# The run-out of a pipelined attention stage in another order, on eight cores

## The edit

1. The last two pairs' transposed scores (14 and 15) are made before the products with the values of quads 4 and 5, not between and behind them.
2. Batch 0's output projection goes to two PSUM banks, one for each tile of 128 tokens, and its residual and the statistics of its layer norm are taken by tile.
3. The first gate product waits for xt_h ahead of its products with xt_h, and for xt_l only ahead of those with xt_l.
4. ScalarE copies quad 4's output after the last exp, not ahead of the last two.

```diff
@@ -142,6 +142,7 @@
         MAXIMA_BANK = 7
         PV_BANK = QUADS * (6,) + (0, 1, 7, 2)
         FIRST_OUT_BANK = 6
+        FIRST_PROJECTED_BANK = (6, 1)
         LAST_OUT_BANK = (4, 5)
         FLAG_BANK = 3
         GU_BANK = (0, 1, 3, 7)
@@ -153,7 +154,7 @@
 
         def way_out(b, t):
 
-            return bank(FIRST_OUT_BANK)[:, DK * P * t:DK * P * (t + 1)] if b == 0 else bank(LAST_OUT_BANK[t])[:, 0:DK * P]
+            return bank((FIRST_PROJECTED_BANK, LAST_OUT_BANK)[b][t])[:, 0:DK * P]
 
 
         x_loaded, ctx_loaded = per_batch(sem, "x_loaded"), per_batch(sem, "ctx_loaded")
@@ -474,14 +475,6 @@
                 nc.vector.tensor_tensor(x1[:, tile, :], way_out(b, t), x1[:, tile, :], ALU.add).then_inc(res_done, 1)
                 dve.wait_ge(res_done, tile + 1)
 
-            def first_residual():
-                tiles = x1[:, 0:NT, :].rearrange("p t d -> p (t d)")
-                dve.wait_ge(wo_ready, NT)
-                dve.wait_ge(bo_added, NT)
-                nc.vector.tensor_tensor(tiles, bank(FIRST_OUT_BANK), tiles, ALU.add).then_inc(res_done, NT)
-                dve.wait_ge(res_done, NT)
-                stats_of(NB, 0)
-
             def residual_and_stats(b):
                 for t in range(NT):
                     residual_attn(b, t)
@@ -538,7 +531,7 @@
                 if s == 2:
                     second_q_low()
             largest_down()
-            first_residual()
+            residual_and_stats(0)
             flag_weights()
             for t in range(NT):
                 normalise_second(0, t)
@@ -674,12 +667,12 @@
                     exp_pair(s - LAG)
                 if s == STEPS:
                     copy_max(s - 1)
-                    copy_pv(QUADS)
                 if s == 1:
                     second_q_high()
                 if s == 2:
                     v_copy(1)
             exp_pair(STEPS - 1)
+            copy_pv(QUADS)
             copy_pv(QUADS + 1)
             act.wait_ge(xt2_ready, NT)
             nc.scalar.activation(xt_h[0][:].rearrange("p k t -> p (k t)"), bank(FIRST_OUT_BANK),
@@ -822,19 +815,23 @@
 
             def scores(s):
 
-                maxima, pair = s < STEPS, LAG <= s < STEPS + LAG
                 for e in range(2):
-                    if maxima:
-                        max_ready(s, e)
-                    if pair and e == 0:
+                    max_ready(s, e)
+                    if s >= LAG and e == 0:
                         pair_ready(s - LAG)
                     for h in range(NT):
-                        if maxima:
-                            score_max(s, e, h)
-                        if pair:
+                        score_max(s, e, h)
+                        if s >= LAG:
                             score_pair(s - LAG, 1 - e, h)
-                if 0 < s <= STEPS:
+                if s > 0:
                     transpose_max(s - 1)
+
+            def last_scores(s):
+
+                pair_ready(s)
+                for e in reversed(range(2)):
+                    for h in range(NT):
+                        score_pair(s, e, h)
 
             def weigh_values(n, k):
 
@@ -845,8 +842,10 @@
                         pe.wait_ge(v_copied, NB)
                     elif n < QUADS:
                         pe.wait_ge(pv_copied, n)
-                    elif n < QUADS + 2:
+                    elif n == QUADS:
                         pe.wait_ge(reduced_max, 2 * STEPS)
+                    elif n == QUADS + 1:
+                        pe.wait_ge(res_done, NT)
                     elif n == QUADS + 2:
                         pe.wait_ge(max_copied, STEPS)
                     else:
@@ -890,6 +889,8 @@
             def project_o(b, t):
                 pe.wait_ge(ot_copied, NT * b + t + 1)
                 pe.wait_ge(w_loaded["o"], 16)
+                if b == 0 and t > 0:
+                    pe.wait_ge(reduced_max, 2 * STEPS)
                 for k in range(DK):
                     last = nc.tensor.matmul(way_out(b, t), ot[b][:, k, P * t:P * (t + 1)], w_f["o"][:, k, :],
                                             start=(k == 0), stop=(k == DK - 1))
@@ -905,10 +906,8 @@
             def gate_up(b, f, split):
                 i = FT * b + f
                 psum = GU_BANK[i % len(GU_BANK)]
-                if f == 0:
-                    pe.wait_ge(xt2_lo, NT * (b + 1))
-                    if not split:
-                        pe.wait_ge(xt_full, b + 1)
+                if f == 0 and not split:
+                    pe.wait_ge(xt_full, b + 1)
                 if i == 0:
                     pe.wait_ge(pv_copied, QUADS + 1)
                 elif i == 1:
@@ -920,6 +919,8 @@
                 for n in range(2):
                     terms = [(w16[n], xt_h[b]), (w16[n], xt_l[b])] if split else [(w32[n], xt[b])]
                     for m, (w, v) in enumerate(terms):
+                        if f == 0 and n == 0 and split:
+                            pe.wait_ge((xt2_hi, xt2_lo)[m], NT * (b + 1))
                         for k in range(DK):
                             last = nc.tensor.matmul(bank(psum)[:, N * n:N * (n + 1)], w[:, k, P * f:P * (f + 1)], v[:, k, :],
                                                     start=(m + k == 0), stop=(m == len(terms) - 1 and k == DK - 1))
@@ -987,7 +988,7 @@
                     if f >= DOWN_LAG:
                         down(1, range(NT), (f - DOWN_LAG,), split)
 
-            for s in range(END):
+            for s in range(STEPS):
                 scores(s)
                 if s == 0:
                     project_q(1, 0)
@@ -1004,19 +1005,25 @@
                 if s == OUT_STEP:
                     for t in range(NT):
                         transpose_o(0, t)
-                if 0 <= s - PROJECT_STEP < NT:
-                    project_o(0, s - PROJECT_STEP)
-                for n in range(NB * QUADS - 2):
+                if s == PROJECT_STEP:
+                    project_o(0, 0)
+                for n in range(QUADS):
                     for k in range(NT):
                         if s == weigh_step(n, k):
                             weigh_values(n, k)
-            count_flags()
-            for k in range(NT):
-                weigh_values(NB * QUADS - 2, k)
-            for t in range(NT):
-                transpose_second(0, t)
-            for k in range(NT):
-                weigh_values(NB * QUADS - 1, k)
+            last_scores(STEPS - 3)
+            transpose_max(STEPS - 1)
+            project_o(0, 1)
+            last_scores(STEPS - 2)
+            last_scores(STEPS - 1)
+            for n in range(QUADS, 2 * QUADS):
+                if n == 2 * QUADS - 2:
+                    count_flags()
+                if n == 2 * QUADS - 1:
+                    for t in range(NT):
+                        transpose_second(0, t)
+                for k in range(NT):
+                    weigh_values(n, k)
 
             pe.wait_ge(flag_set, 1)
             large = pe.value_load(w_large[0:1, 0:1], min_val=0, max_val=P)
```

## The program it belongs to

```python
x = x + attention(layernorm(x), ctx)      # 16 heads of 16, softmax over 256 context rows
x = x + swiglu(layernorm(x))              # gate and up: 256 -> 768, silu(gate) * up, down: 768 -> 256

scores = einsum('bhnd,bhmd->bhnm', Q, K) * SCALE
attn = softmax(scores, axis=-1)
out = einsum('bhnm,bhmd->bhnd', attn, V).transpose(...).reshape(b, n, h * d)
return out @ Wo + bo
```

## Baseline

| | |
|---|---|
| device time, 3 runs | 77.75 us median, 77.47 to 77.75 |
| the profiled execution | 78.05 us |
| its span, slowest core | 76.0 us (eight cores: 74.2 to 76.0) |
| TensorE matmul busy | 67.4 us, 89% of the span |
| VectorE, ScalarE, GpSimd busy | 50.5, 40.8, 28.7 us |
| chain of waits by engine | PE 60%, DVE 22%, issue 4%, ACT 4% |
| granted TensorE clock, slowest core | 1.000 |

### One profiled run, no edit

One profiled execution on the slowest core, in us unless ns is written; L12 is line 12 of the kernel. 1 busy time (PEld: TensorE's weight loads), 2 busy tenths in 40 slices (PEclk: granted clock), 3 DMA queues, 4 the chain that ended last, 5 costly groups with the idle time before them and its releaser, 6 DMA issues.

```text
span 76.0 us, 1569 instructions; the slowest of 8 cores (74.2 to 76.0 us)
## 1 busy us (share of the span) xinstructions
PE 67.4 (89%) x587; PEld 44.8 (59%) x587; DVE 50.5 (66%) x114; ACT 40.8 (54%) x80; POOL 28.7 (38%) x39
## 2 busy tenths in 40 slices
PE   1999999999997899999998999979999899999700
PEld 1999968565453434335444553539888588888200
DVE  4565028669679798988999969453588842685710
ACT  0620062551538987888677867695562653456200
POOL 5959000300400059999999902100084451000000
PEclk9999999999999999999999999999999999999999
DMA  0989932533549803994000000000000000040022
GB/s 0 265 169 267 312 124 71 165 96 101 191 33 133 255 2 36 140 183 67 0 4 0 9 0 0 0 0 0 9 0 0 0 0 0 0 138 9 0 75 72
DMA packets 5944, 5.56 MB, mean 73 GB/s; under 512 B 560, under 2 KB 5168, under 8 KB 5936
## 3 DMA queue, kind: packets, MB, share of 16 engines
q1 hardware_dynamic: 3744, 3.41, 15.0%
q0 software_dynamic: 1328, 1.18, 12.0%
q10 hardware_dynamic: 864, 0.85, 4.3%
HBM read 4.52 MB, written 0.52 MB: 66 GB/s over the span
## 4 chain that ended last, share of the span: by engine, by line
PE 60%; DVE 22%; issue 4%; ACT 4%; POOL 2%; ACTq 2%; DVEq 0%; POOLq 0%
PE banks L924 11%; PE banks L946 9%; DVE neg_max L425 9%; PE banks L782 8%; PE banks L855 7%; PE banks L938 6%; PE banks L894 3%; PE banks L796 3%; PE banks L727 3%; DVE largest L441 2%; PE banks L762 2%; ACTq L213 2%; DVE stats L361 2%; DVE xn L386 2%; PE banks L799 1%
## 5 line engine op out<-in xcount | busy, mean ns | idle before, releaser
L425 DVE TENSOR_REDUCE neg_max<-banks 128x2 f16<-128x512 f32 x32 | 20.6, 691 | 3.1 <-PE banks L782 3.0
L614 ACT ACTIVATE probs<-banks 128x1024 f32<-128x1024 f32 x16 | 16.3, 1019 | 0.5 <-PE banks L817 0.5
L782 PE MATMUL banks<-k_stack,q_stack 64*128 64x256 f16 x64 | 10.9, 274 | 1.3 <-DVE neg_max L425 0.6
L817 PE MATMUL banks<-q_aug,k_stack 64*128 64x256 f16 x64 | 10.5, 274 | 0.0
L924 PE MATMUL banks<-xt_h,w 128*128 128x256 f16 x48 | 9.2, 273 | 0.5 <-DVE xt_l L467 0.5
L855 PE MATMUL banks<-probs,v_pad 128*32 128x256 f32 x128 | 9.2, 387 | 0.0
L924 PE MATMUL banks<-xt_l,w 128*128 128x256 f16 x48 | 9.2, 273 | 0.0
L608 ACT ACTIVATE q_aug<-banks 128x256 f16<-128x256 f32 x16 | 6.1, 384 | 5.5 <-PE banks L799 5.3
L782 PEld LDWEIGHTS banks<-k_stack,q_stack 64*128 64x128 f16 x64 | 3.6, 94 | 9.1 <-DVE neg_max L425 7.5
L946 PE MATMUL banks<-ident 128*128 128x128 f32 x34 | 7.0, 399 | 1.7 <-POOL ones L271 1.7
L639 ACT ACTIVATE probs<-banks 128x256 f32<-128x256 f32 x12 | 4.6, 384 | 6.7 <-PE banks L924 5.6
(11 more groups left out here) (84 smaller groups left out, 107.3 us busy)
## 6 DMA issues: line engine op xcount, KB each, us to landing
x<-in_x SPq DMA_DIRECT2D x2, 256.0 KB, 5.2
out<-x SPq DMA_DIRECT2D x4, 128.0 KB, 2.3
w<-in_wg POOLq DMA_DIRECT2D x1, 384.0 KB, 6.9
w<-in_wu POOLq DMA_DIRECT2D x1, 384.0 KB, 6.3
w<-in_wd POOLq DMA_DIRECT2D x1, 384.0 KB, 7.5
ctx_f<-in_ctx_t ACTq DMA_DIRECT2D x2, 128.0 KB, 5.4
wq_f<-in_wq SPq DMA_DIRECT2D x1, 256.0 KB, 5.6
wv_f<-in_wv SPq DMA_DIRECT2D x1, 256.0 KB, 8.7
```

The costliest lines, as they stand in the source:

```text
L425: nc.vector.tensor_reduce(neg_max[s % NEG_MAXES][:, :, HALF * e], bank(MAX_BANK[e]).rearrange("q (h k) -> q h k", h=NT), AXX, ALU.max, neg ...
L614: nc.scalar.activation(probs[b][:, p].rearrange("k e j q -> k e (j q)"), banks[:, first:first + 2, :], ACT.Exp).then_inc(pair_exp, 1)
L782: last = nc.tensor.matmul(bank(MAX_BANK[e])[:, N * h:N * (h + 1)], q_stack[b][half(e), column(b, p), P * h:P * (h + 1)], k_stack[b][half(e ...
L817: last = nc.tensor.matmul(bank(SCORE_BANK[s % 2] + e)[:, N * k:N * (k + 1)], k_stack[b][half(e), column(b, p), P * k:P * (k + 1)], q_aug[s ...
```

## Measured

Run time went down by 1.2%.

| | before | changed |
|---|---|---|
| device time, median of 4 runs | 77.72 us (77.47 to 77.75) | 76.81 us (76.42 to 77.05) |
| ratio, with its 95% interval | | 0.9878 (0.985 to 0.9907) |
| span of the slowest core in the profile | 76.0 us | 74.9 us |
| second projection to first transposes of batch 1 (TensorE, slowest core) | 8.09 us | 7.25 us |

The kernel became 0.9 us faster, 1.2%. The last line of the table is the stretch in which the two orders differ, taken between two marks that both kernels have: the start of batch 0's second output projection and the start of batch 1's transposes between the first two gate products (43.76 to 51.85 us before, 43.65 to 50.90 us after). On all eight cores it takes 8.08 to 8.09 us before and 7.23 to 7.25 us after.

The account below looks back on a forecast made before the run. TensorE was taken as nearly full between the last maxima and the first gate product; 0.22 us from the closed flag gap plus 0.22 us of hidden work, 0.44 us, gave 77.3 us, 8 times in 10 between 76.9 and 77.75 us.

Parts of the forecast that it names:

- two terms: Ahead of the first gate product: 0.22 us from the closed flag gap and 0.22 us from work hidden behind making xt_l.
- The first residual starts while the second tile is being projected: Batch 0's residual starts before 44.94 us; statistics and flags come about half a microsecond earlier, closing the 0.2 us flag-count gap.
- The first products with xt_h run while VectorE still makes xt_l: At the first gate product, two products with xt_h, about 0.22 us, are hidden while xt_l is made until near 50.7 us.
- The new order adds and removes no matrix product, it only moves them.: On TensorE between the last maxima and the first gate product: products are only moved; no gain of its own was booked.
- The new order could win 0.76 us at most: Ceiling on the gain ahead of the first gate product, of which 0.44 us was forecast; the rest stays waiting for xt_l.
- the two gaps: TensorE's idle time: 0.16 us ahead of the flag count and 0.54 us ahead of the first gate product.
- Pair 15's scores arrive when their maximum is just copied: Early scores: pair 15 needs its copied maximum near 45.0 us, TensorE arrives near 45.1 us, so the risk is small.
- if ScalarE held them up, 77.9 us: ScalarE's exp of pair 13 delays pair 15's scores and all value products by 0.3 to 0.5 us, giving 77.9 us.

## Afterwards

### Why the prediction was wrong

The prediction was 77.3 us, from 0.44 us of gain in two terms, with 76.9 us as the low end. Measured were 76.81 us, 0.91 us less than before and below that low end. **The direction and both terms were right; a third term was left out, and it is the largest single piece of the gain. From the second output projection of batch 0 to the first transposes of batch 1 TensorE takes 0.84 us less. 0.37 us of that is TensorE spending less on changes between ways of splitting its array, and 0.47 us are the two terms forecast. The first part counts only because batch 0's residual, flags and norm now come earlier too.** With the order of scores and value products undone and all else changed, the kernel took 77.26 us beside 76.81 us, and that stretch 7.62 us beside 7.25; with that order alone in the kernel before, it took 77.90 us beside 77.79 us, and the stretch 8.09 us as before.

Point by point:

- *The first residual starts while the second tile is being projected; the flags come about half a microsecond earlier, and the gap of about 0.2 us ahead of the flag count closes.* Right. The flags' last instruction ended at 47.61 us before and at 46.88 us after (0.62 us earlier, counted from the second projection), and the gap is gone. Without the new order this part shortened the way from the second projection to the transposes of batch 0's norm from 5.01 to 4.75 us, 0.26 us.
- *The first products with xt_h run while VectorE still makes xt_l, worth 0.22 us.* Right in size: from the first wait for xt_l to the next work it is 0.67 us, where it was 0.88 us, in every kernel that has the new waits. This rests on the traces; no run had these waits alone. The two together were forecast at 0.44 us and are 0.47 us in the kernel with the order undone. Its time, 77.26 us, is what was predicted for the whole change.
- *"The new order adds and removes no matrix product, it only moves them."* This is the step that failed: the forecast took from it that TensorE's own time stays the same, and put the effect of the order on it at nothing. It read TensorE as nearly full because the rows show no gap between groups, and in the rows a change of split leaves none. The number of products did stay the same (587), but their time did not. A group of 16 value products between two groups of scores took 1.01 us from start to start, and two such groups in one piece took 1.75 us. Two groups of 4 scores took 0.65 us, and one of 8 took 0.55 us.
- *The new order could win 0.76 us at most*, the two gaps. Wrong for the same reason: TensorE won 0.84 us in this stretch (8.09 to 7.25 us on the slowest cores), more than all its idle time there, since busy time fell too. The gain of this stretch arrives at the end: behind it, TensorE waits once more, for 0.3 us, in both kernels, and on the eight cores the rest of the span takes 23.6 to 24.2 us before and 23.6 to 24.0 us after. The remaining 0.07 us of the 0.91 us in device time are inside the interval of the measurement and not explained.
- *Pair 15's scores arrive when their maximum is just copied; if ScalarE held them up, 77.9 us.* This did not happen: the scores of pairs 14 and 15 follow each other without a gap, 8 products in 0.55 us.

That a change of split is what costs was tested by itself, in the changed kernel. Three small whole-array products put between value products of 32 columns each made the way from the second projection to the flag count 0.77 us longer (3.32 to 4.09 us) and the kernel 77.59 us; three products just as small, but of 32 columns like their neighbours, made it 0.09 us longer and the kernel 76.97 us. Both kinds were 16 bit and streamed 32 columns, so neither the number format nor the number of products explains the difference. Nor is a whole-array product dear among its own kind: two transposes of 128 columns that follow another whole-array product take 0.11 us from start to start (43.54 to 43.65 us in the changed kernel). Each whole-array product between value products causes two changes of split, so one change costs (0.26 - 0.03) / 2, about 0.12 us. The old order had three more changes than the new one between the second projection and the value products of quad 6, about 0.35 us by that price. On the same way to the flag count 3.67 us were measured with the order undone and 3.32 us with the new order, 0.35 us less.

The Trainium skill, "TensorEngine Tiling (Array Packing)", section "Key Properties", says that "Changing tiling mode (not just tile) drains the TensorE". The traces fit this: in the kernel with the three whole-array products the load of their weights starts only 0.01 us ahead of the product, after a stretch of 0.41 us without any load, while the narrow ones' weights are loaded 0.22 us ahead, under the running products. The Trainium skill, "TensorE: Matmul & The Clock Gate", section "Step-by-step: what each phase is for", says that TensorE pulls a weight load ahead of running products when the row groups don't conflict or when the load goes to the background weight buffer. The narrow products show such a pull, the whole-array ones don't.

The order of ScalarE's work changed along with that of the products, and was undone along with it. It is not the cause: in the kernel with both undone TensorE waits for nothing between the second projection and the flag count, so the 0.35 us there lie in its own groups.

The price could have been read before the change. The timeline of the kernel before has value products in groups of 8 and of 16:

```profile
30.26 0.64 PE L855 MATMUL banks<-probs,v_pad 128*32 128x256 f32 x8
30.83 0.28 PE L782 MATMUL banks<-k_stack,q_stack 64*128 64x256 f16 x1
...
34.87 1.07 PE L855 MATMUL banks<-probs,v_pad 128*32 128x256 f32 x16
35.87 0.28 PE L782 MATMUL banks<-k_stack,q_stack 64*128 64x256 f16 x1
```

From start to the next start, 8 take 0.57 us and 16 take 1.00 us. Eight more cost 0.43 us, so 0.14 us of each group do not depend on its size. That is the price of one change, within 0.03 us of what the experiment gave. The same two groups also give the joined one: four times 0.43 us is 1.72 us, and the 32 products with the flag count, a product of the same split, behind them took 1.75 us.

### What to carry to other kernels

When the order of an engine's work changes, compare what a group costs from its start to the next start at two group sizes; the part that doesn't grow with the size is won each time two groups are joined. On TensorE, keep products that split the array the same way together. Before such a gain is booked, look for the wait that takes its place: here TensorE's 0.37 us were worth nothing until VectorE's chain to the flags was shortened by more (0.62 us), and the shortening of that chain alone was worth 0.26 us ahead of the gate.

### What the runs showed of the hardware

- A change between value products of 128x32 and a product on the whole array costs TensorE about 0.12 us, even when the product between streams only 32 columns; a product of the same split as its neighbours costs 0.03 us or less. With scores of 64x128 in place of the whole array, three changes more cost 0.35 us.
- The idle time in the rows does not show this price: the records have PE busy straight through a change, because the modelled ends overlap what follows. The weight loads show it, as idle time put down to "issue", and so do the distances between starts.
- The stretch of TensorE repeats to 0.02 us over the eight cores of a run, in each of the six kernels, while the spans of the cores differ by up to 1.8 us. The difference of two orders is read far more finely between two marks in the stretch than from spans or device times.
